# Weight pieces per product, a fourth early one-hot, shared tile stores and filler matmuls in a recommendation tower

## The edit

The weight pieces of group 1 are issued by ScalarE at every product instead of at every second one. VectorE makes four one-hots before its first table split instead of three. ScalarE issues two of the very first tile's four stores. Filler matmuls of the identity run around the first id spreads. Near the end, VectorE copies the last transposes before the last two h1 splits, the scores of the last but one group come from the summed h2, and GpSimd instead of ScalarE issues one of the last loads.

```diff
@@ -359,7 +359,8 @@
                 if q > 1:
                     sp.wait_ge(x1_packed, 16 * N_MOVES * (q - 1))
-                for j in range(PACK):
+                for j in range(PACK // 2 if (q, b) == (0, 0) else PACK):
                     sp.dma_start(*stored_block(q, b, j)).then_inc(gram_stored[b], 16)
             def pack_x1(q):
@@ -439,6 +440,7 @@
             pool.wait_ge(last_gram_copied[0], CHUNKS)
             pool.wait_ge(last_gram_copied[1], CHUNKS)
+            pool.dma_start(*last_block(*KT_BLOCKS[0][1])).then_inc(last_x1_pool[0], 16)
             for kt in range(PAIR_KT):
                 pool.dma_start(*last_block(*KT_BLOCKS[kt][2])).then_inc(last_x1_pool[kt], 16)
@@ -512,11 +514,13 @@
                 elif q == LAST:
                     pe.wait_ge(last_features_made, 3)
-            def keep_busy(n):
-                pe.wait_ge(gram_copied, CHUNKS)
+            def keep_busy(n, buffer=1):
+                if buffer == 1:
+                    pe.wait_ge(gram_copied, CHUNKS)
                 for _ in range(n):
-                    nc.tensor.matmul(ps_g[1][:, 0, :], ident[:, :], ident[:, :], start=True, stop=True)
+                    nc.tensor.matmul(ps_g[buffer][:, CHUNK - 1, :], ident[:, :], ident[:, :], start=True, stop=True)
             def gram_chunk(q, b, c):
                 n = b * CHUNKS + c
@@ -594,6 +598,9 @@
                 n = KT_ROWS[kt]
                 for m in range(M1):
+                    if kt == PAIR_KT and m >= 2:
+                        pe.wait_ge(h2_copied, M2 * (LAST - 1) + m - 1)
                     w = slice(m * 128, (m + 1) * 128)
                     last = split_products(last_h1_banks[m], w1_high[0:n, kt, w], w1_low[0:n, kt, w],
                                           x1_high[0:n, kt, :], x1_low[0:n, kt, :], kt == PAIR_KT, kt == PAIR_KT - 1)
@@ -611,10 +618,10 @@
                         if kt == M1 - 1:
                             last.then_inc(last_h2_made, 1)
-            def last_layer3(u, kt):
+            def last_layer3(kt):
                 for b in range(SLOTS):
-                    last = nc.tensor.matmul(last_y_banks[b][:, u:u + 1], h2[:, kt, tile_cols(b)], w3_sb[:, kt:kt + 1],
+                    last = nc.tensor.matmul(last_y_banks[b][:, 1:2], h2[:, kt, tile_cols(b)], w3_sb[:, kt:kt + 1],
                                             start=(kt == 0), stop=(kt == M2 - 1))
                 return last
@@ -634,8 +641,10 @@
             for i in range(2):
                 spread_ids(i)
             pe.wait_ge(ident_ready, 2)
+            keep_busy(6, 0)
             pe.wait_ge(onehot_made, 1)
             spread_ids(2)
+            keep_busy(2, 0)
             for q in range(LAST):
                 first_tile(q)
                 if q > 0:
@@ -667,12 +676,13 @@
             layer2(LAST - 1)
             pe.wait_ge(dense_high, GROUPS)
             pe.wait_ge(dense_low, GROUPS)
-            pe.wait_ge(h2_copied, M2 * LAST)
             last_layer1(PAIR_KT)
             pe.wait_ge(last_gram_copied[0], CHUNKS)
             pe.wait_ge(last_gram_copied[1], CHUNKS)
-            last_layer3(0, 0)
-            last_layer3(0, 1).then_inc(y_made, 1)
+            pe.wait_ge(h2_summed, LAST)
+            for b in range(SLOTS):
+                last = nc.tensor.matmul(last_y_banks[b][:, 0:1], h2_sum[:, tile_cols(b)], ones[:, :], start=True, stop=True)
+            last.then_inc(y_made, 1)
             for kt in range(PAIR_KT):
                 pe.wait_ge(last_x1_high, 1 + kt + 1)
@@ -681,7 +691,7 @@
             last_layer2()
             for kt in range(M2):
                 pe.wait_ge(last_h2_copied[kt], 1)
-                last = last_layer3(1, kt)
+                last = last_layer3(kt)
             last.then_inc(y_made, 1)
         @block.vector
@@ -777,11 +787,11 @@
             nc.vector.tensor_copy(ids_cast[:, :], ids_by_table[0:N_ONEHOT, 0, :]).then_inc(ids_casted, 1)
             dve.wait_ge(row_ids_cast, 1)
-            make_onehots(0, 0, LATE_TABLES + 1)
+            make_onehots(0, 0, ONEHOT_BUFS + 1)
             for i in range(N_SPLIT):
                 split_table(i)
-                if LATE_TABLES + 1 + i < N_ONEHOT:
-                    make_onehot(0, LATE_TABLES + 1 + i)
+                if ONEHOT_BUFS + 1 + i < N_ONEHOT:
+                    make_onehot(0, ONEHOT_BUFS + 1 + i)
             for q in range(GROUPS):
                 if q == 0:
@@ -821,10 +831,13 @@
                     sum_h2(q - 1)
                 make_onehots(q + 1, 1, ONEHOT_BUFS)
-            for m in range(M1):
+            for m in range(2):
                 split_h1(LAST - 1, m)
-                if 2 + m < len(BATCHES[LAST]):
-                    copy_transposes(LAST, 2 + m)
+                copy_transposes(LAST, 2 + m)
+            for i in range(4, len(BATCHES[LAST])):
+                copy_transposes(LAST, i)
+            for m in range(2, M1):
+                split_h1(LAST - 1, m)
             split_dense(LAST)
             for c in range(CHUNKS - 1):
                 copy_last_gram(c)
@@ -836,6 +849,7 @@
                 dve.wait_ge(h2_made, M2 * (LAST - 1) + m + 1)
                 nc.vector.tensor_scalar(h2[:, m, :], h_bank(m), b2_sb[:, m:m + 1], 0.0, op0=ALU.add, op1=ALU.max)\
                     .then_inc(h2_copied, 1)
+            sum_h2(LAST - 1)
             for kt in range(PAIR_KT):
                 split_last_x1(1 + kt, tile_cols(1), slice(kt, kt + 1))
             for m in range(M1):
@@ -911,8 +925,8 @@
                     if q == 0 and i == N_ONEHOT - 1:
                         split_late_table(0)
                         split_late_table(1)
-                    if q == 1 and i % 2 == 0:
-                        split_weights(i // 2)
+                    if q == 1 and i < len(WEIGHT_PARTS) - 1:
+                        split_weights(i)
                     if i % 2 == 1 or i == ONEHOTS[q] - 1:
                         copy_products(q, i // 2)
                     for k in batches_after(q, i):
@@ -945,8 +959,9 @@
                     if b == 0:
                         act.wait_ge(last_x1_packed[0][kt], 16 * len(KT_BLOCKS[kt]))
                     else:
-                        act.wait_ge(last_x1_packed[1][kt], 16 * (len(KT_BLOCKS[kt]) - 1))
-                        act.wait_ge(last_x1_pool[kt], 16)
+                        from_pool = 2 if kt == 0 else 1
+                        act.wait_ge(last_x1_packed[1][kt], 16 * (len(KT_BLOCKS[kt]) - from_pool))
+                        act.wait_ge(last_x1_pool[kt], 16 * from_pool)
                 at = slice(0, 128), slice(kts[0], kts[-1] + 1), cols
                 nc.scalar.activation(x1_high[at], x1[at], ACT.Copy).then_inc(last_x1_high, 1)
@@ -954,6 +969,10 @@
                 for m in blocks:
                     act.wait_ge(h1_made, M1 * u + m + 1)
                     nc.scalar.activation(h1_high[:, m, :], h_bank(m), ACT.Relu).then_inc(h1_high_made, 1)
+            def scale_h2(u):
+                act.wait_ge(h2_copied, M2 * (u + 1))
+                nc.scalar.activation(h2_part[:, :], h2[:, 0, :], ACT.Copy, scale=w3_sb[:, 0:1]).then_inc(h2_scaled, 1)
             def relu2(u):
@@ -962,8 +981,7 @@
                     act.wait_ge(h2_made, M2 * u + m + 1)
                     nc.scalar.activation(h2[:, m, :], h_bank(m), ACT.Relu, bias=b2_sb[:, m:m + 1])\
                         .then_inc(h2_copied, 1)
-                act.wait_ge(h2_copied, M2 * (u + 1))
-                nc.scalar.activation(h2_part[:, :], h2[:, 0, :], ACT.Copy, scale=w3_sb[:, 0:1]).then_inc(h2_scaled, 1)
+                scale_h2(u)
             def copy_scores(u):
                 act.wait_ge(y_made, u + 1)
@@ -984,6 +1002,9 @@
                 if q == LAST:
                     continue
                 if q == 0:
+                    act.wait_ge(gram_copied, CHUNKS)
+                    for j in range(PACK // 2, PACK):
+                        act.dma_start(*stored_block(0, 0, j)).then_inc(gram_stored[0], 16)
                     split_late_table(3)
                 else:
                     relu1(q - 1)
@@ -1011,8 +1032,9 @@
             act.wait_ge(x1_low_made, LAST)
             act.wait_ge(last_gram_copied[0], CHUNKS)
             act.wait_ge(last_gram_copied[1], CHUNKS)
-            for kt in range(PAIR_KT):
+            for kt in range(1, PAIR_KT):
                 act.dma_start(*last_block(*KT_BLOCKS[kt][1])).then_inc(last_x1_packed[1][kt], 16)
+            scale_h2(LAST - 1)
             for kt in range(PAIR_KT):
                 split_last_x1(1, tile_cols(1), range(kt, kt + 1))
```

## What the kernel has to compute

```python
combined = jnp.concatenate([dense_features[:, None, :], sparse_features], axis=1)   # 2048 x 27 x 128
interactions = jnp.einsum('bfd,bgd->bfg', combined, combined)
z = interactions[:, iu, ju]                        # 351 pairs above the diagonal
h = jnp.concatenate([z, r_dense_features], axis=1) # 479
h = jnp.maximum(h @ W_top1 + b_top1, 0.0)          # 479 -> 512
h = jnp.maximum(h @ W_top2 + b_top2, 0.0)          # 512 -> 256
y = h @ W_top3                                     # 256 -> 1
```

## Where the time went without the edit

| | before |
|---|---|
| median of three runs | 384.54 us |
| the profiled execution's own time | 383.06 us |
| its span | 381.0 us |
| mean granted TensorE clock | 0.987 |
| TensorE matmul busy | 358.2 us (94%) |
| VectorE busy | 240.2 us (63%) |
| ScalarE busy | 160.3 us (42%) |
| GpSimd busy | 255.1 us (67%) |
| chain of waits: TensorE / VectorE / DMA / ScalarE | 87% / 4% / 3% / 2% |

### One profiled run, no edit

One profiled execution on the slowest core, in us unless ns is written; L12 is line 12 of the kernel. 1 busy time (PEld: TensorE's weight loads), 2 busy tenths in 40 slices (PEclk: granted clock), 3 DMA queues, 4 the chain that ended last, 5 costly groups with the idle time before them and its releaser, 6 DMA issues.

```text
span 381.0 us, 7579 instructions
## 1 busy us (share of the span) xinstructions
PE 358.2 (94%) x3138; PEld 349.2 (92%) x3138; DVE 240.2 (63%) x213; ACT 160.3 (42%) x276; POOL 255.1 (67%) x277
## 2 busy tenths in 40 slices
PE   4998879759999999999999999999999999999997
PEld 3787879649999999999999999999999999999986
DVE  7799387842479724993479535981499246964432
ACT  2687645423451353423452344335253345234522
POOL 6777777777770677757775777777777777777110
PEclk9999999959999999999999999999999999999999
DMA  7997554325423344435424534435425542422200
GB/s 196 249 252 223 188 106 94 90 55 186 93 67 63 92 158 104 83 86 174 91 71 90 160 101 93 91 90 181 98 68 112 185 91 68 99 86 61 54 20 3
DMA packets 59197, 42.63 MB, mean 112 GB/s; under 512 B 47364, under 2 KB 52258, under 8 KB 58268
## 3 DMA queue, kind: packets, MB, share of 16 engines
q1 hardware_dynamic: 49617, 24.54, 25.9%
q0 software_dynamic: 8704, 17.41, 17.2%
q10 hardware_dynamic: 843, 0.21, 0.3%
HBM read 36.73 MB, written 5.20 MB: 110 GB/s over the span
## 4 chain that ended last, share of the span: by engine, by line
PE 87%; DVE 4%; DMA 3%; ACT 2%; issue 2%; SPq 1%; DVEq 0%; ACTq 0%
PE ps_g L481 35%; PE ps_g L528 23%; PE ps_t L497 7%; PE ps_m L547 5%; PE ps_m L548 5%; PE ps_m L549 5%; DVE onehot L707 3%; PE ps_g L477 3%; PE ps_g L542 2%; DMA table_raw<-in_tbl_dram 1%; DMA x<-last_gram 1%; DMA gram_dram<-gram 1%; SPq L363 1%; PE ps_m L450 1%; DVE w_low L762 1%
## 5 line engine op out<-in xcount | busy, mean ns | idle before, releaser
L429 POOL DMA_INDIRECT emb<-in_tbl_dram,ids_all x264 | 250.7, 950 | 99.6 <-issue 77.4
L707 DVE TENSOR_TENSOR onehot<-ids_by_table,ps_m 128x2048 fp32r<-128x2048 int32 x66 | 147.2, 2280 | 18.0 <-ACT h L963 12.7
L481 PE MATMUL ps_g<-onehot,table_high 125*128 125x256 f32 x592 | 146.4, 288 | 9.7 <-DVE onehot L707 7.4
L481 PE MATMUL ps_g<-onehot,table_low 125*128 125x256 f32 x592 | 142.4, 282 | 0.0
L481 PEld LDWEIGHTS ps_g<-onehot,table_high 125*128 125x128 f32 x592 | 112.6, 190 | 12.2 <-issue 8.4
L481 PEld LDWEIGHTS ps_g<-onehot,table_low 125*128 125x128 f32 x592 | 113.0, 191 | 0.0
L528 PE MATMUL ps_g<-featT 128*104 128x104 f32 x960 | 91.0, 255 | 2.9 <-ACT gram L927 1.7
L528 PEld LDWEIGHTS ps_g<-featT 128*104 128x104 f32 x960 | 89.6, 172 | 3.9 <-issue 1.9
L927 ACT ACTIVATE gram<-ps_g 104x832 f32<-104x832 f32 x60 | 51.6, 862 | 42.1 <-PE ps_g L528 37.6
L875 ACT ACTIVATE featT<-ps_g 128x512 f32<-128x512 f32 (+1 forms) x40 | 23.0, 576 | 71.1 <-PE ps_g L481 70.1
L497 PE MATMUL ps_t<-ident,emb 128*128 128x128 f32 x264 | 41.3, 276 | 0.4 <-DVE featT L718 0.4
(11 more groups left out here) (80 smaller groups left out, 286.9 us busy)
## 6 DMA issues: line engine op xcount, KB each, us to landing
gram_dram<-gram SPq DMA_DIRECT2D x60, 84.5 KB
ids_by_table<-in_ids_t_dram SPq DMA_DIRECT2D x4, 1152.0 KB
table_raw<-in_tbl_dram SPq DMA_DIRECT2D x10, 448.0 KB
emb<-in_tbl_dram,ids_all POOLq DMA_INDIRECT x264, 2.7
ids_by_table<-in_ids_t_dram SPq DMA_DIRECT2D x3, 1280.0 KB
w_raw<-in_W_top_dram SPq DMA_DIRECT2D x1, 1024.0 KB, 22.3
x<-in_dense_t_dram SPq DMA_DIRECT2D x7, 128.0 KB
x<-gram_dram SPq DMA_DIRECT2D x7, 78.0 KB
```

Source lines behind the costliest of these rows:

```text
L429: pool.indirect_dma_start(out=emb[:, slot, k, :], out_offset=None, in_=tables[GATHERED_TABLES[f]][:, :], in_offset=bass.IndirectOffsetOnAx ...
L481: last = nc.tensor.matmul(onehot_rows(q, i, 1), part[:, table, dims], rows[:, k, :], start=(k == 0 and part is table_high), stop=(k == OH_ ...
L707: nc.vector.tensor_tensor(onehot[:, n % ONEHOT_BUFS, :, :], ids_at.unsqueeze(1).to_broadcast(shape), rows_at.unsqueeze(2).to_broadcast(sha ...
```

## Measured

Run time went down by 2.5%.

The changed kernel takes 375.73 us (median of four runs, 374.29 to 376.01), the kernel before beside it 385.19 us: a ratio of 0.9751, 95% interval 0.9711 to 0.979. The profiled execution took 375.91 us with a span of 374.0 us, 7.0 us shorter than the profiled one of before. A ratio here is estimated from the single executions and can differ by up to 0.002 from the quotient of the two medians.

The account below looks back on a forecast made before the run. TensorE was taken to bound the kernel from 90 us on, leaving the first 90 us and the tail; 8.5 + 1.5 + 0.8 = 10.8 us of gains gave 373.7 us, rounded to 374.2 us, range 371 to 378.

Parts of the forecast that it names:

- Group 1: Largest term: a ScalarE weight piece per product removes VectorE's waits and TensorE's long gap with its halved clock; 8.5 us.
- the ring: In group 1: VectorE waits for ScalarE's high part, issued every second product, whose products need the waiting one-hots; opening it, 7 us.
- The start: Filler may win 1.5 us on the first product; fourth one-hot partly uses VectorE's idle 2.81 us; counted 0.8 us.
- The stores: Storing the first tile by two queues lands it about 1.7 us earlier, shortening TensorE's wait behind it; 1.5 us taken.
- The tail: End of the kernel: one load moves between queues and shortens nothing on the chain; 0 us.
- The rival by which the gain would be lost to gathers: Start delayed 1.2 us, earlier TensorE held by GpSimd's gathers at 1.25 us each, all given back: 386 us; slower 0.02.

## Afterwards

### Why the prediction was right in size, in part by luck, and wrong in three of its terms

The changed kernel was forecast at 374.2 us (10.8 us of gains off the 384.54 us of before, rounded up by 0.5) and measured 375.73 us against 385.19 us. The main cause of the gain is ScalarE's weight piece at every product of group 1. With that one edit alone the kernel took 376.05 us, a ratio of 0.9779 (0.9738 to 0.982) to the kernel before, where the whole change has 0.9751. The rest of the change brings nothing that shows in the medians: in the profiles its start costs 2.4 us and its stores and its tail give back 0.9 us.

**Group 1 (the second of the eight groups of tiles), forecast 8.5 us: right in size.** The argument was a ring. VectorE makes one-hots in turn with low parts of the weights; the low part waits for ScalarE's high part; ScalarE had issued one only at every second product, behind copies of products that need VectorE's next one-hot. The stretch fell from 32.23 to 23.65 us, by 8.58 us, in the changed kernel and with the edit alone. The split into 7 us of waits and 1.5 us of clock was off: with TensorE kept busy by filler matmuls in the gaps, the clock stayed at 1.00, VectorE's waits stayed (1.61 and 4.38 us, where they had been 1.61 and 5.35), and the stretch took 29.80 us. So 2.4 us was clock and 6.2 us the ring. The prediction counted the whole of the 5.35 us wait as the ring's, but 1.0 us of it was itself the slow clock: the product and the transposes that ScalarE's piece stood behind ran slow (2.74 and 0.87 us, with the gaps filled 2.15 and 0.44 us).

In the trace of before TensorE stood idle for 1.91 us before the product at 76.06 us. The granted clock fell within that product, at about 77 us, and was 0.50 from 78 to 87 us, through a second idle stretch of 4.73 us. The Trainium skill, "TensorE: Matmul & The Clock Gate", section "HAM oscillation — how this bites in real kernels", describes a wait that leaves the next burst of matmuls at the low clock. The trace agrees for the product behind the second stretch, 3.57 us instead of 2.12, and with the gaps filled the profiled execution had none of it.

**The start, forecast 0.8 us faster: it was 2.4 us slower.** The failed step is "used only in part by the fourth one-hot, since it needs the first product's buffer, and the one-hot after it waits for the second product while one more split is left. I count 0.8 us". The waits were named there, but the sum still counted the 2.81 us as partly usable and took nothing for the order of the table splits behind them. In the kernel before VectorE's work ran without a gap from the first split, so the start hung on the table's landing: in four profiles with three early one-hots the pair products start 30.14 to 30.17 us behind the start of the first split table's high part. A fourth early one-hot hangs it on the second product instead, and every product waits for a split that comes one one-hot (2.2 us) later: in the four profiles with four early one-hots the pair products start 27.37 to 27.39 us behind the fifth one-hot. Alone the fourth made the kernel slower, 386.77 against 383.57 us, ratio 1.0071 (1.0047 to 1.0095), in part perhaps by a halved clock behind the stores. With it taken out of the changed kernel, the pair products start at 42.37 instead of 44.32 us and the kernel took 374.27 us against 375.73, a difference within the two intervals. The filler did shorten the first product, from 6.43 to 4.21 us, but it also pushed its start from 6.98 to 8.44 us, so the product ended 0.8 us earlier and not 1.5 us. With three early one-hots that earlier end moves nothing: the pair products start 30.17 us behind the high part with the filler and 30.14 to 30.17 us without it.

**The stores, forecast 1.5 us: 0.2 us in the two profiles, some 0.8 us over eight.** The failed step is that two queues land the tile 1.7 us earlier. Two issues of about 0.85 us each do leave the chain, but the landing behind them grows: one issue of 0.99 us and then 4.41 us of landing, where it was three issues and 2.91 us. From the last copy of the first tile to the first of the second it took 6.63 to 7.62 us in the five profiles with one queue and 6.08 to 6.42 us in the three with two. The Trainium skill, "DMA: Bandwidth & Descriptors", section "Issuing engines are not separate DMA queues", states that a second issuing engine saves only the sequencer's time to initiate. The trace agrees and shows that even this is given back in part, since the landing grew by 1.5 us.

**The tail, forecast 0: 0.6 us faster.** "Moves one load between queues and shortens nothing on the chain" was wrong: the loads of the last tile were what the chain waited for. From VectorE's last pair copies to ScalarE's next piece it took 5.40 us (363.57 to 368.97) with ScalarE issuing it and takes 4.97 us (357.22 to 362.19) with GpSimd issuing it. No experiment moved this load by itself, but the kernel before with only the fourth early one-hot, where ScalarE issues it, has 5.41 us, and the changed kernel without filler 4.98 us. Whether the moved load alone gives the 0.6 us is not shown, since the change also reorders VectorE's copies and the last scores: with the weight pieces alone the chain ran through TensorE's own work there and not through this load, and the last stretch took 289.83 us all the same. Over the profiles that stretch took 289.83 to 289.97 us in the four without the tail's edits and 288.72, 289.25 and 289.34 us in three with them; the fourth, 290.70 us, had the halved clock in the tail. The chain of the kernel before there, and that of the changed kernel:

```profile
364.43 4.51 DMA x<-last_gram
368.97 0.32 ACT x_high L951
```

```profile
358.66 0.58 POOL x L443
359.25 2.85 DMA x<-last_gram
362.19 0.32 ACT x_high L966
```

The profiles' terms sum to +2.44 - 0.24 - 8.58 - 0.62 = -7.00 us, where 10.8 us of gains were forecast. So it is partly luck that the forecast time lies only 1.5 us off: the start and the stores were 4.5 us too good, the tail 0.6 us too bad, and another 2.5 us came from a difference that no term holds, since the medians lie 9.5 us apart. That difference is explained only in part: the profiled execution of before was its shortest, and no trace of a longer one was taken. A kernel that is the one before but for the fourth early one-hot shows a candidate, a second stretch of halved clock behind the wait for the stores, which cost 1.55 us there (4.73 against 3.18 us for the same 32 matmuls). The other twenty executions of before whose clock is on record point the same way: at a mean clock of 0.989 or 0.991 their spans were 381.1 to 382.7 us, at 0.984 or 0.987 they were 383.3 to 384.0 us. But the profiled one had 381.0 us at 0.987, so for the kernel before the cause stays open. The rival by which the gain would be lost to gathers did not appear: TensorE has no wait for a gather in the changed kernel.

### What to carry to other kernels

Where two engines prepare operands in turn for a third, set down which of one engine's pieces stands behind the consumer's progress, and issue each piece as soon as its own inputs allow; one misplaced condition cost 8.6 us here. Before moving work into an engine's idle time, ask what each moved piece waits for and what the pieces that it overtakes were feeding: VectorE's idle 2.8 us were not usable, as the piece put there had to wait for a product that ended only after them (at 13.41 us, where the idle stretch ended at 13.31). When a gap closes, count the granted clock behind it as part of the gap, and check by filling the gap alone.

### What the runs showed of the hardware

- The profile's granted clock reads 1.00 in the first microseconds, yet in the timeline the first product took 5.9 to 6.7 us in the five profiles without filler matmuls ahead of it and the second 3.7 us, the same work. With filler from 3.9 us on the first took 4.4, 4.3 and 3.6 us in the three profiles that have the same instructions up to there, so what the filler buys varies by over half a microsecond from run to run.
- A wait of TensorE has a price behind it that comes and goes: the 32 pair products behind the store wait took 3.18 us in six of the eight profiles, and 4.73 and 4.79 us in the two others, whose granted clock fell to 0.57 (60 to 64 us) and 0.67 (57 to 60 us). The wait's length does not tell which: TensorE had stood idle for 1.12 to 2.66 us before the six, for 2.04 and 2.15 us before the two. In the tail the same three layer-1 steps took 4.54 or 6.04 us.
- ScalarE's first work on the first split table, which waits for the table to land, began anywhere from 11.74 to 12.87 us with the same loads issued in the same order, and in the four kernels with three early one-hots the whole start moved with it.
